# A cross-attention layer: steps of the tail move into the last batch of the loop

## The edit

The items of the last batch (WORK_LAST) and the order of what follows it (TAIL) are rewritten by hand. Tail steps have lower-case letters now, and a number for the tile: w the transposes of a weight, y the projection, h its layer norm, x transposes, q and k projections of queries and keys and the block-diagonal keys, v values, a and b the two halves of the scores and softmax, c and d the transposes of their probabilities, o the product with the values, p its transposes, z the projection, i the layer norm, r, f and g the feed-forward part. Of the first three tiles, the steps v0 to o0, a1 to d1 and a2, with k0 to k2, stand in the last batch. On each engine one function, tail_part, does a step, in the loop and after it. The weights are loaded in three parts, the first four of them a batch earlier. The buffers are laid out anew: the first three tiles share one block-diagonal buffer, one of probabilities and one of values, so that a tile waits until the tile before it has been read (wait_before); the fourth has its own.

```diff
     WORK_LAST = turns_of(
-        "J7 T S M A P0 P1 E V0 P2 P3",
-        "S P0 P1 M P2 E V2 P3 V1",
-        "S M P0 P1 P2 V4 E P3 V3",
-        "S M P0 R P1 P2 P3 V5 E V6",
-        "S T M Y0 Y1 A E P0 P1 Y2 P2 P3",
-        "S M P0 P1 P2 P3 E W0 W1 W2 W3",
-        "S M P0 P1 P2 P3 E R W4 X0 W5 X1",
-        "P0 P1 P2 P3 W6 X2 T QK0 QK1 A QK2",
+        "w1 T J7 A P0 S P1 w0 M y0 E V6 w5 P2 P3 y1",
+        "S P0 M P1 w4 P2 E y2 P3",
+        "V0 S h2 M P0 w2 P1 P2 w3 P3 V3 V5 E V4 V1 x0",
+        "S R P0 x1 M q0 P1 P2 P3 E",
+        "S w6 v0 k0 M V2 b0 a0 T E q1 A k1 P0 P1 P2 P3",
+        "S M P0 x2 P1 c0 E a1 P2 P3",
+        "S M d0 q2 E P0 o0 P1 P2 k2 P3",
+        "P0 P1 P2 P3 R b1 T c1 A a2 d1",
     )
+    TAIL = turns_of(
+        "y3 v1 p0 h3 b2 o1 x3 c2 v2 d2 q3 o2 p1 k3 z0 p2 z1 a3 z2 b3 v3 i2 d3 c3 o3 r0 p3 r1 z3 f0 i3 r2 f1 "
+        "g0 r3 f2 f3 g1 g2 g3"
+    )[0]
...
-    STAGES = ["Y", "X", "QK", "V", "S0", "S1", "T0", "T1", "O", "OT", "Y2", "X3", "F", "FV"]
-    SKEW = [0, 1, 2, 3]
-    LATE_SKEW = [2, 2, 2, 3]
-    NORM_TILES = [range(0, 3), range(3, 4)]
-    TAIL = sorted(((n, j) for n in range(len(STAGES)) for j in range(TJ) if j >= EARLY or n >= 3),
-                  key=lambda nj: (nj[0] + (SKEW if nj[0] < STAGES.index("X3") else LATE_SKEW)[nj[1]], nj[1]))
...
+        W_PARTS = [range(0, 4), range(4, 6), range(6, NW)]
...
+        def wait_before(eng, stage, j):
+
+            if 0 < j < EARLY:
+                wait_done(eng, stage, j - 1)
...
             for b in range(LAST):
+                if b == LAST - 1:
+                    for n in W_PARTS[0]:
+                        load_late_w(n)
...
+                else:
+                    for n in W_PARTS[1]:
+                        load_late_w(n)
...
@@ vector
+            def tail_part(stage, j):
+                if stage in "wxvcdpf":
+                    return
+                if stage in "hi":
+                    tiles = norm_tiles(stage, j)
+                    wait_read(dve, *(("y" if stage == "h" else "z", n) for n in tiles))
...
+                    layernorm(tiles, xn2, xn2_ready if stage == "h" else xn3_ready)
+                    return
...
+                if stage == "k":
...
+                    wait_read(dve, ("q", j))
+                    wait_before(dve, "a", j)
+                    for b2 in range(2):
+                        nc.vector.tensor_tensor(
+                            k2_diag(j)[:, b2],
+                            k2T(j)[:, 0, b2 * LQ:(b2 + 1) * LQ].unsqueeze(1).broadcast_to([P, HH, LQ]),
+                            head_mask.unsqueeze(2).broadcast_to([P, HH, LQ]), ALU.mult).then_inc(diag_ready[0], 1)
...
+                elif stage in HEADS:
+                    half = HEADS.index(stage)
+                    s = bank[:, :].rearrange("p (h k) -> p h k", k=LQ)
+                    link(nc.vector.tensor_reduce(max2[:, j, half, :], s, AX.X, ALU.max))
+                    wait_before(dve, "cd"[half], j)
+                    nc.vector.tensor_tensor(p2(j)[:, half], s,
+                                            max2[:, j, half, :].unsqueeze(2).broadcast_to([P, HH, LQ]),
+                                            ALU.subtract).then_inc(freed, 1)
...
             for stage, j in TAIL:
...
+                tail_part(stage, j)
```

More of the change, by code:

```diff
@@ L87, in turns_of @@
     def turns_of(*turns):
-        return [[(item.rstrip("0123456789"), int(item.lstrip("ACDEFGHJKLMNPQRSTVWXY") or 0)) for item in turn.split()] for turn in turns]
+        return [[(item[0], int(item[1:] or 0)) for item in turn.split()] for turn in turns]
     HEAD = turns_of(
@@ L138, in perceiver_layer @@
     EARLY = TJ - 1
+    HEADS = "ab"
+    NO_BANK = "SMENRhik"
     def use_key(b, g, kind, n):
@@ L271, in perceiver_layer @@
         stacked = [sem(f"stacked{g}") for g in range(G)]
-        tail_w_loaded = sem("tail_w_loaded")
+        tail_w_loaded = [sem(f"tail_w_loaded{n}") for n in range(3)]
         out_stored = sem("out_stored")
@@ L300, in perceiver_layer, with w_part, w_nat @@
         tring = Ring(tail_banks, [sem(f"tfilled{n}") for n in range(8)], [sem(f"tfreed{n}") for n in range(8)])
-        w_nat = part(flat_k, 0, NW, DH, D)
-        wT6 = part(flat_c, 0, 6, DH, D)
-        wT1 = part(flat_s, 0, DH, D)
+        AT_DIAG = 3 * EARLY * D
+        W_PARTS = [range(0, 4), range(4, 6), range(6, NW)]
+        def w_part(n):
+            return next(i for i, ws in enumerate(W_PARTS) if n in ws)
+        def w_nat(n):
+            return part((flat_s, flat_c, flat_k)[w_part(n)], (n * DH * D, (n % 4 + 4) * DH * D, AT_DIAG)[w_part(n)], DH, D)
         def wT(n):
-            return wT6[:, n] if n < 6 else wT1
+            return part(flat_c, n * DH * D, DH, D) if n < 4 else part(flat_s, (n - 4) * DH * D, DH, D)
         W_Q, W_K, W_V, W_O, W_FR, W_FK, W_FV = range(NW)
@@ L335, in perceiver_layer, with place, wait_done, wait_read @@
         sum_ready = sem("sum_ready")
[L336 to L341, removed]
+        def place(stage, j):
+            return (ring, USE[stage, j]) if (stage, j) in USE else (tring, TUSE[stage, j])
+        def wait_done(eng, stage, j):
+            at, u = place(stage, j)
+            at.wait_filled(eng, u)
+        def wait_read(eng, *steps):
+            for stage, j in steps:
+                at, u = place(stage, j)
+                at.wait_taken(eng, [u])
+        def wait_before(eng, stage, j):
+            if 0 < j < EARLY:
+                wait_done(eng, stage, j - 1)
+        def norm_tiles(stage, j):
+            last = [n for kind, n in STEPS if kind == stage and n < j]
+            return range(last[-1] + 1 if last else 0, j + 1)
+        def wait_weights(eng, *ns):
+            for n in ns:
+                wait_done(eng, "w", n)
         max2 = sb("max2", [P, TJ, DH, HH], F32)
@@ L436, in _ @@
                 stack_keys(0)
+                for n in range(NC):
+                    ring.wait_filled(sp, USE["C", b + 1, n])
                 if b + 2 < B:
-                    for n in range(NC):
-                        ring.wait_filled(sp, USE["C", b + 1, n])
                     load_context(sp, b + 2)
+                else:
+                    for n in W_PARTS[1]:
+                        load_late_w(n)
                 sp.wait_ge(scores_ready, b * G + G)
@@ L564, in exps @@
                                      accum_out=psums[:, g:g + 1]).then_inc(probs_ready, 1)
-            def take_qk(j, bank, freed):
-                for n, dst in enumerate((q2T, k2T)):
-                    for half in range(DH):
[L570 to L573, removed]
+            def tail_part(stage, j):
+                if stage in "yhkozig" or (stage == "q" and j < EARLY):
+                    return
+                at, u = place(stage, j)
+                at.wait_filled(act, u)
+                bank, freed = at.bank(u), at.freed[u % at.n]
+                if stage == "w":
+                    if j >= 4:
+                        wait_weights(act, j - 4)
+                    if j == 0:
+                        for n in range(NC):
+                            ring.wait_filled(act, USE["C", LAST, n])
+                    copy(wT(j)[:, :, :], bank[:, :].rearrange("p (t d) -> p t d", t=DH)).then_inc(freed, 1)
+                elif stage == "x":
+                    if j == 0:
+                        for g in range(G):
+                            act.wait_ge(stacked[g], stackings(g, LAST))
+                    copy(xnT2(j).rearrange("p t c -> p (t c)"), bank[:, 0:D]).then_inc(freed, 1)
+                elif stage == "q":
+                    for n, dst in enumerate((q2T, k2T)):
+                        for half in range(DH):
+                            c0 = (n * DH + half) * P
+                            last = nc.scalar.activation(dst(j)[:, half], bank[:, c0:c0 + P], ACT.Identity,
+                                                        bias=sbv_col[:, n, half:half + 1])
+                    last.then_inc(freed, 1)
+                elif stage == "v":
+                    if j == 0:
+                        wait_weights(act, 3)
+                    wait_before(act, "o", j)
+                    for h2 in range(2):
+                        last = nc.scalar.activation(
+                            v2(j)[:, :, :, h2 * VW:h2 * VW + DK].rearrange("p b g d -> p (b g) d"),
+                            bank[:, :].rearrange("p (a h d) -> p a h d", h=2, d=DK)[:, :, h2, :],
+                            ACT.Identity, scale=pair_mask[:, h2 * DK:h2 * DK + 1])
+                    last.then_inc(freed, 1)
+                elif stage in HEADS:
+                    half = HEADS.index(stage)
+                    at.wait_taken(act, [u])
+                    rows = p2(j)[:, half]
+                    nc.scalar.activation(rows, rows, ACT.Exp, scale=DK ** -0.5).then_inc(p2_ready[half], 1)
+                elif stage in "cd":
+                    wait_before(act, "o", j)
```

(182 more changed lines are left out.)

253 lines of the change are left out of this document (50 added, 203 removed).

## The computation

```
x:   (8, 64, 256)        ctx: (8, 1601, 256)      16 heads of 16
x = x + xattn(layernorm(x), ctx)    # softmax(q k^T / 4, masked) v, then @ Wo + bo
x = x + attn(layernorm(x))          # the same among the 64 tokens of a batch
x = x + ffn(layernorm(x))
# ffn: xr, xk = mixes of x with the token before it
#      sigmoid(xr @ W_r.T) * (square(relu(xk @ W_k.T)) @ W_v.T)
```

## The kernel as it stood

| | before |
|---|---|
| time, median of 3 runs (lowest to highest) | 477.39 us (475.34 to 481.23) |
| time of the profiled execution | 475.66 us |
| its span in the trace | 473.6 us |
| TensorE busy | 434.8 us (92%) |
| VectorE, ScalarE, GpSimd busy | 304.0, 323.0, 37.3 us |
| TensorE waits from 380 us on, longest | 5.1 us, transposes (L951) after a layer norm (L732) |
| the next | 3.3 us, scores (L1024) after the masking (L768) |
| last batch's second product with the values (L1075) | 406.97 to 410.02 us |

### One profiled run, no edit

One profiled execution on the slowest core, in us unless ns is written; L12 is line 12 of the kernel. 1 busy time (PEld: TensorE's weight loads), 2 busy tenths in 40 slices (PEclk: granted clock), 3 DMA queues, 4 the chain that ended last, 5 costly groups with the idle time before them and its releaser, 6 DMA issues.

```text
span 473.6 us, 10980 instructions
## 1 busy us (share of the span) xinstructions
PE 434.8 (92%) x4468; PEld 396.7 (84%) x4468; DVE 304.0 (64%) x562; ACT 323.0 (68%) x606; POOL 37.3 (8%) x45
## 2 busy tenths in 40 slices
PE   3999798999999999999999989999999977879966
PEld 3887698999899989999999989999989966736654
DVE  5556466686667656775777567757676663486584
ACT  3736778777787877887688758876886638025532
POOL 3096200000000000000000000000000010331000
PEclk9999899999999999999999999999999997989989
DMA  8589929930995199339915990698078710000001
GB/s 253 163 202 272 228 50 238 260 71 16 199 268 131 36 221 269 86 78 249 241 46 107 258 225 23 133 256 222 1 156 183 197 61 1 1 0 1 1 1 46
DMA packets 36033, 64.52 MB, mean 136 GB/s; under 512 B 5064, under 2 KB 29264, under 8 KB 35984
## 3 DMA queue, kind: packets, MB, share of 16 engines
q1 hardware_dynamic: 35040, 61.46, 53.4%
q0 software_dynamic: 944, 2.37, 1.8%
HBM read 21.62 MB, written 2.62 MB: 51 GB/s over the span
## 4 chain that ended last, share of the span: by engine, by line
PE 57%; SPq 12%; DMA 12%; DVE 9%; ACT 7%; issue 2%; ACTq 0%; DVEq 0%
PE ring L963 18%; PE ring L951 13%; SPq L381 10%; PE ring L1075 8%; DMA context<-in_ctx_dram 6%; PE score_banks L1024 6%; PE ring L980 4%; DMA k_stack<-keysT 4%; ACT probs L562 3%; PE ring L956 2%; PE score_banks L956 2%; DVE keysT L760 2%; ACT keysT L556 1%; DMA keysT<-in_L_ffn_W_v_dram 1%; DVE probs L768 1%
## 5 line engine op out<-in xcount | busy, mean ns | idle before, releaser
L540 ACT ACTIVATE probsT<-ring 128x512 f32<-128x512 f32 (+2 forms) x260 | 124.5, 520 | 64.6 <-PE ring L951 61.1
L768 DVE CUSTOM_DVE_ANT_0 probs<-score_banks,mask_add 128x1608 f32<-128x1608 f32 x64 | 117.1, 1830 | 18.6 <-PE score_banks L1024 17.8
L951 PE MATMUL ring<-cst,probs 128*128 128x128 f32 x848 | 117.0, 280 | 5.6 <-ACT probs L562 1.6
L562 ACT ACTIVATE probs<-probs,xmin 128x1608 f32<-128x1608 f32 x64 | 104.9, 1639 | 16.4 <-DVE xmin L768 15.2
L951 PEld LDWEIGHTS ring<-cst,probs 128*128 128x128 f32 x848 | 95.0, 142 | 14.4 <-ACT probs L562 4.2
L1024 PE MATMUL score_banks<-k_stack,q_stack 96*128 96x512 f32 (+1 forms) x256 | 61.1, 361 | 8.5 <-DMA k_stack<-keysT 4.8
L760 DVE SCALAR_TENSOR_TENSOR keysT<-ring,cols,keysT 128x402 fp32r<-128x402 f32 x64 | 39.4, 633 | 43.0 <-ACT keysT L556 42.5
L963 PE MATMUL ring<-wv_hi,ctxT_hi 128*128 128x256 f32 x208 | 62.1, 299 | 0.0
L963 PE MATMUL ring<-wv_lo,ctxT_hi 128*128 128x256 f32 x208 | 58.7, 282 | 0.0
L963 PE MATMUL ring<-wv_hi,ctxT_lo 128*128 128x256 f32 x208 | 58.5, 281 | 0.0
L1024 PEld LDWEIGHTS score_banks<-k_stack,q_stack 96*128 96x128 f32 x256 | 43.7, 189 | 16.5 <-issue 6.4
(11 more groups left out here) (158 smaller groups left out, 473.0 us busy)
## 6 DMA issues: line engine op xcount, KB each, us to landing
k_stack<-keysT SPq DMA_DIRECT2D x192, 201.0 KB, 4.6
context<-in_ctx_dram SPq DMA_DIRECT2D x7, 1536.0 KB
q_stack<-q_pairs SPq DMA_DIRECT2D x45, 64.0 KB, 3.9
mask_b<-in_mask_BxSxS_bf_dram SPq DMA_DIRECT2D x16, 100.1 KB, 4.7
context<-in_ctx_dram SPq DMA_DIRECT2D x3, 512.0 KB, 7.0
q_pairs<-spare POOLq DMA_DIRECT2D x2, 448.0 KB, 6.9
q_pairs<-probsT POOLq DMA_DIRECT2D x2, 448.0 KB, 9.1
context<-in_ctx_dram SPq DMA_DIRECT2D x8, 65.0 KB
```

The source lines that it names most:

```text
L540: return nc.scalar.activation(dst, src, ACT.Copy)
L562: nc.scalar.activation(probs[:, g % 2, 0:KS], probs[:, g % 2, 0:KS], ACT.Exp, bias=xmin[:, g % 2:g % 2 + 1], scale=-1.0, accum_out=psums[: ...
L768: nc.vector.tensor_tensor_reduce(out=probs[:, g % 2, 0:KS], in0=scores_flat[:, 0:KS], in1=mask_add[:, :], scale=1.0, scalar=3.0e38, op0=AL ...
L951: last = nc.tensor.transpose(dst[0:width, n * P:n * P + rows], src, ident[0:rows, 0:rows])
```

## Forecast, written ahead of the run

TensorE was taken to be short of work in last batch and tail; 4.35 and 3.22 us idle plus 3.1 us lost clock, smaller effects balancing, gave 11 us off 477.4, so 466.5 us, range 458 to 475.

## Measured

The edit saved 3.7% of the run time.

| | before | after |
|---|---|---|
| time, median | 477.20 us (475.34 to 481.23, 4 runs) | 463.45 us (457.73 to 542.76, 4 runs) |
| ratio to before, 95% interval | | 0.963 (0.958 to 0.969) |
| span of the profiled execution | 473.6 us | 459.0 us |
| TensorE busy, mean granted clock | 434.8 us, 0.982 | 429.5 us, 0.992 |

The ratio leaves out two disturbed runs of the changed kernel that its median holds (one took 542.76 us at a clock of 0.754), so it shows a little more gain than the two medians. Measured again beside the last experiment, the changed kernel took 460.24 us against 478.75 us, a ratio of 0.962 (0.953 to 0.971).

A forecast was written before the change was run, and what follows sets the result against it.

The forecast's parts named there:

- The hole in the last batch: Last batch from 388 us: layer norm idles TensorE 4.35 of 7 us; moved two turns earlier, beside value products, it stops.
- The moved steps as filling for that hole: Last batch: attention steps moved in from the tail, some 10 us of TensorE work, can fill the idle time at 388.
- The hole in the tail: Tail from 451 us: 3.22 of 7 us idle TensorE should mostly close, other tiles' leftovers lying between the last tile's steps.
- The balance put at nothing: A little more gain from smaller gaps, against about as much loss from new waits in the last tile's chain.
- the 10.7 us of the sum: Last batch and tail: idle TensorE of 4.35 and 3.22 us plus 3.1 us of lost clock, 10.7 us in all.
- only idle time and lost clock could shrink: Tail: TensorE's busy time, four tiles in step, can't shrink; gain can come only from idle time and lost clock.
- the two windows of the sum: The 7 us from 388 in the last batch and from 451 in the tail, with 4.35 and 3.22 us idle TensorE.
- The way to a slower kernel: Last batch: 10.7 us of softmax and diagonal steps on VectorE delay masking and scores; about 482 us, slower chance 0.09.

The follow-up runs named there:

- the last experiment: Against the kernel with layer norm and weights earlier but no attention steps moved: tail reordered to put the last tile first; 466.49 us, ratio 0.974.

## Afterwards

### Why the prediction was right, and where its reasons were not

The main cause: at the end of the kernel TensorE waits less, and its clock stays up. Between the first product with the values in the last batch's list and the end (118.7 us before, 102.9 us after), TensorE was idle for 21.1 us before and for 9.1 us after, and its busy time fell from 97.7 to 93.8 us at a higher clock: 12.0 and 3.9 us. Two things did most of it. The layer norm of three tiles came early enough in the last batch, which together with the new layout is worth 6.2 us. And the last tile's chain (projection, layer norm, attention, layer norm, feed-forward) no longer stands in line behind the steps of the other three tiles: the order of the tail is worth 5.5 to 7.7 us, and the attention steps moved into the batch 1.9 to 4.1 us, depending on which of the two is changed first. From the start of the last product with the values the tail took 66.6 us before and 48.5 us after; the batch ahead of it grew by 2.3 us.

With the other tiles' leftovers taken out altogether, the tail still took 46.8 us, but at a clock of 0.73 instead of 0.96. So these leftovers cost the chain little in all; what they delay and what they save it in clock was not told apart.

- **The forecast time.** 466.5 us and 11 us of gain were forecast; the medians give 463.45 us and 13.75 us, and the ratio, 0.963, rather 17.5 us. Direction and range held; the gain was sized too small. That the forecast came so close is in part luck: one of its terms came out near its price, one about twice as large, and the filling that was to bring the first about did little.
- **The hole in the last batch.** The prediction said that VectorE's first layer norm leaves TensorE idle from 388 us on, with a lost clock behind it, 4.35 us and 2.2 us, and that an earlier layer norm beside the value products closes it. This held. With the earlier layer norm and no attention step in it, the batch, from its first product with the values to its last, went from 52.1 to 48.35 us and its clock from 0.93 to 1.00. As the third tile's query and key projection, 2.05 us, had also moved from the tail into this batch, the closed hole is worth some 5.8 us, near the 6.5 us priced.
- **The moved steps as filling for that hole.** Some 10 us of TensorE work were to go into it. This step failed. The earlier layer norm closes the hole without them. With them, and the tail by stage as before, the batch grew by 5.9 us (48.35 to 54.2 us) for 8.1 us more of TensorE work (45.5 to 53.6 us): they filled 2.2 us of idle time that was left there. The tail shrank by 7.8 us, about as much as TensorE's busy time in it (50.5 to 43.1 us), and the last tile's first scores came 18.9 us after the last product instead of 26.4 us. The net is 1.9 us with the tail by stage, and 4.1 us with a tail that puts the last tile first (102.9 us for batch and tail against 107.0 us). That freeing VectorE for the last tile adds to this is not shown.
- **The hole in the tail.** 3.22 us of idle TensorE and 0.9 us of clock were to close, because other tiles' steps lie between the last tile's. The cause was right, and the term was too small. With the same steps moved, the new order of the tail alone took 7.9 us off it (56.4 to 48.5 us): 4.9 us of idle TensorE (13.3 to 8.3 us) and 3.0 us of busy time, at a clock of 0.96 instead of 0.90. From the last tile's product with the values to the transposes of its feed-forward part the old order took 17.3 us, with the layer norm of three tiles and their transposes ahead; the new one takes 11.2 us.
- **The balance put at nothing.** Smaller gaps were to be worth about as much as new waits in the last tile's chain would cost. This term failed. Against the 10.7 us of the sum, batch and tail lost 15.8 us, some 5 us more, and no new wait took that back: TensorE's longest wait in the changed kernel from 340 us on is 1.2 us. That only idle time and lost clock could shrink was right, but the two windows of the sum held 7.6 of the 21.1 us of idle time. What stood ahead of the last tile's first steps was in neither of them: its projection came 4.5 us instead of 8.4 us after the last product, and its first scores 19.3 us instead of 28.9 us.
- **The way to a slower kernel.** VectorE's added steps, 10.7 us by its rows, were to hold up the masking and so the scores. VectorE did do 10.5 us more in the batch, but TensorE had no listed wait for the masking there. The batch grew because TensorE was full, busy for 53.6 of its 54.4 us.

The parts add up along one path. The earlier layer norm with the new layout takes 3.8 us off the batch and 2.4 us off the tail, the moved steps net 1.9 us, and the order nets 7.7 us. Together 15.8 us, the 118.7 - 102.9 us of batch and tail. The span shows 14.6 us, since what lies ahead took 1.3 us longer in that execution. The earlier transposes of the weights and the buffers' new layout were not tried apart from the earlier layer norm. What the moved steps are worth depends on how good an order is found without them. One such order was poor, with 71.1 us of tail: it put the last tile's layer norm behind other tiles' steps on VectorE, and TensorE waited 6.1 us for it.

### What to carry to other kernels

At the end of a kernel follow the chain of the last piece of work step by step, and ask at each step whose work stood ahead of it on the same engine. The idle time and the lost clock of the busiest engine say how much there is to win, but over the whole stretch and not in its largest holes alone: here two windows showed 7.6 of 21.1 us of idle time. To take the other pieces' work out is a test of what they cost the chain, to be read beside the clock: here 48.5 us became 46.8 us, at 0.73 instead of 0.96. Steps moved into a loop that is nearly full cost there most of what TensorE spends on them, here 5.9 of 8.1 us, and win little more than the idle time that they fill.

### What the runs showed of the hardware

A tail with less work in it was hardly faster, and one reason is that TensorE's clock fell. With the last tile alone the granted clock stood at 0.73 over the tail, against 0.96 in the changed kernel, and the same projection took 3.75 us at 0.50 and 1.95 us at 1.00. The Trainium skill says of this, under "TensorE: Matmul & The Clock Gate", Part 1, that "the default state is throttled, and activity releases the throttle". The two stretches agree: 0.50 and 1.00 are the two levels, 1.2 and 2.4 GHz.

The block-diagonal step takes VectorE two operations. In the changed kernel they took 1.28 us by themselves and up to 2.99 us where GpSimd did its half beside them. Timeline of the changed kernel:

```profile
385.80 2.49 POOL L589 TENSOR_TENSOR keysT<-keysT,cst 128x512 f32<-128x512 f32 x2 [7.50 <-PE ring L1090]
385.85 2.99 DVE L817 TENSOR_TENSOR keysT<-keysT,cst 128x512 f32<-128x512 f32 x2
...
406.80 1.28 DVE L817 TENSOR_TENSOR keysT<-keysT,cst 128x512 f32<-128x512 f32 x2
...
410.05 2.04 POOL L589 TENSOR_TENSOR keysT<-keysT,cst 128x512 f32<-128x512 f32 x2 [13.05 <-PE ring L1116]
```

GpSimd's half took 2.49 us beside VectorE's and 2.04 us apart from it. The Trainium skill, under "SBUF — State Buffer", section "SBUF: two separate sides", says that a VectorE operation with two SBUF inputs and a GpSimd operation that reads SBUF take turns at one pair of ports, each holding it for a whole instruction. The times come near that: side by side the two halves took 3.04 us (385.80 to 388.84 us), one after the other they would take 3.32 us (1.28 + 2.04). No run here took the overlap away by itself. The 1.28 us at which the prediction priced such a step hold only where GpSimd is not at work beside it.
